# Stages of a node tile over seven steps, and SiLU as a tanh and one VectorE operation, in a graph layer with a mixture of experts

## The edit

A tile's stages are spread over seven steps: the lags grow from at most 4 to at most 7, the two `lift` stages stand in different quarters, `gate` comes between `turn_h` and `lift(0)`, and `up(0)` follows the `pairx` of the step before. One loop with bounds checks replaces the hand-written endings. The layer norm on VectorE is cut in two (`rows_in`, `rows_out`) with a bucket's `hot` between them, while GpSimd makes the inverse root. SiLU becomes Tanh of half the argument on ScalarE and `(tanh + 1) * u` on VectorE (`swish`); the factor one half is in the copy `turned_h`. The gate's result moves from bank 3 to the upper half of bank 4.

```diff
+DEPTH = 7
...
-        def stages(eng, bucket, stage, ending):
-
-
-
-            def step(i, half, part=4):
-                loop = not isinstance(i, int)
-                for q in range(part):
-                    bucket(i, 4 * half + q)
-                    for lag, run in stage[q]:
-                        if loop or 0 <= 2 * i + half - lag < NT:
+        def stages(bucket, stage, loop):
+
+
+
+            def step(n_, i, half):
+                for q in range(4):
+                    if n_ is None or 4 * n_ + q < PAIRS:
+                        bucket(i, 4 * half + q)
+                    for lag, run, over in stage[q]:
+                        if n_ is None or 0 <= n_ - lag < NT + over:
                             run(2 * i + half - lag, (half - lag) % 2)
 
-            for n_ in range(4):
-                step(n_ // 2, n_ % 2)
-            with eng.Fori(2, (PAIRS - 1) // RING) as i:
-                step(i, 0)
-                step(i, 1)
-            for n_ in range((PAIRS - 1) // RING * 2, NT - 1):
-                step(n_ // 2, n_ % 2)
-            step((NT - 1) // 2, (NT - 1) % 2, part=PAIRS - 4 * (NT - 1))
-            for run, t in ending:
-                run(t, t % 2)
+            for n_ in range(DEPTH // 2 * 2 + 2):
+                step(n_, n_ // 2, n_ % 2)
+            with loop(DEPTH // 2 + 1, (NT - 1) // 2) as i:
+                step(None, i, 0)
+                step(None, i, 1)
+            for n_ in range((NT - 1) // 2 * 2, NT + DEPTH):
+                step(n_, n_ // 2, n_ % 2)
...
-            choose(gp, lambda: roots(NT + 1), general)
+            choose(gp, lambda: roots(NT + 2), general)
...
-                act.activation(hs[par], u[par], ACT.Silu).then_inc(s["sil_out"], 1)
+                act.activation(hs[par], u[par], ACT.Tanh, scale=0.5).then_inc(s["tanh_out"], 1)
...
-                act.activation(ht[par], ps[5][:, 0:D].rearrange("p (k n) -> p k n", k=2), ACT.Copy).then_inc(s["th_sb"], 1)
+                act.activation(ht[par], ps[5][:, 0:D].rearrange("p (k n) -> p k n", k=2), ACT.Copy, scale=0.5).then_inc(s["th_sb"], 1)
...
-                stages(act, take_sums, (((1, squares(0)), (3, turned_x)), ((1, squares(1)), (2, turned_h)),
-                                        (), ((3, gelu(0)), (3, gelu(1)), (1, silu))),
-                       [(squares(0), NT - 1), (squares(1), NT - 1), (gelu(0), NT - 4), (gelu(1), NT - 4), (silu, NT - 2),
-                        (turned_x, NT - 3), (turned_h, NT - 2), (gelu(0), NT - 3), (gelu(1), NT - 3), (silu, NT - 1),
-                        (turned_x, NT - 2), (turned_h, NT - 1), (gelu(0), NT - 2), (gelu(1), NT - 2),
-                        (turned_x, NT - 1), (gelu(0), NT - 1), (gelu(1), NT - 1)])
+                stages(take_sums, (((2, squares(0), 0),), ((4, turned_h, 0), (6, gelu(0), 0)), ((2, squares(1), 0),),
+                                   ((3, silu, 0), (6, gelu(1), 0), (5, turned_x, 0))), act.Fori)
...
-            def n1(t, par, gates=3):
-
+            def n1(t, par):
                 pe.wait_ge(s["red_sb"], 2 * t + 2)
                 pe.wait_ge(s["n1_read"], t + 1)
-                pe.wait_ge(s["g_read"], t + 4 - gates)
...
+            def n2(t, par, alone=0):
                 pe.wait_ge(s["th_sb"], t + 1 + 1)
                 pe.wait_ge(s["y_read"], t + 1)
+                pe.wait_ge(s["g_read"], t + 1 + 2 * alone)
...
-            def gate(t, par, ahead=2):
-
+            def gate(t, par, alone=0):
                 pe.wait_ge(s["h_sb"], 2 * t + 2 + 2)
-                pe.wait_ge(s["n1_read"], (min(t + ahead, NT - 1) if isinstance(t, int) else t + ahead) + 1 + 1)
+                pe.wait_ge(s["y_read"], (min(t + 2, NT) if isinstance(t, int) else t + 2 - alone) + 1)
                 pe.wait_ge(s["g_read"], t + 3)
                 for m in range(HID // L):
-                    done = nc.tensor.matmul(ps[3][:, 0:NE], hh[:, m, :], wgs[:, m, :], start=(m == 0), stop=(m == HID // L - 1))
+                    done = nc.tensor.matmul(ps[4][:, D:D + NE], hh[:, m, :], wgs[:, m, :], start=(m == 0), stop=(m == HID // L - 1))
...
-                stages(pe, sums, (((1, up(0)), (3, turn_x), (4, gate)), ((1, up(1)), (2, turn_h)),
-                                  ((1, n1), (2, n2)), ((3, lift(0)), (3, lift(1)))),
-
-                       [(n1, NT - 2), (n2, NT - 3), (up(0), NT - 1), (up(1), NT - 1), (lift(0), NT - 4), (lift(1), NT - 4),
-                        (lambda t, par: n1(t, par, gates=4), NT - 1), (turn_x, NT - 3), (lambda t, par: gate(t, par, ahead=3), NT - 4),
-                        (turn_h, NT - 2), (n2, NT - 2), (lift(0), NT - 3), (lift(1), NT - 3),
-                        (turn_x, NT - 2), (gate, NT - 3), (turn_h, NT - 1), (n2, NT - 1), (lift(0), NT - 2), (lift(1), NT - 2),
-                        (turn_x, NT - 1), (gate, NT - 2), (lift(0), NT - 1), (lift(1), NT - 1), (gate, NT - 1)])
+                stages(sums, (((2, up(0), 0),), ((3, n1, 0), (4, turn_h, 0), (7, gate, 0), (6, lift(0), 0)),
+                              ((2, up(1), 0), (4, n2, 0)), ((6, lift(1), 0), (5, turn_x, 0))), pe.Fori)
...
-            def layer_norms(n_, h, f):
+
+            def rows_in(n_, h, f, g=None):
                 sm, k = s["ln_v"], 3 * n_
                 if h:
                     t, par = h
                     dve.wait_ge(s["n1_ps"], t + 1 + 2)
                     dve.wait_ge(s["sil_out"], t + 1)
                     dve.tensor_tensor(u[par], ps[3][:, 0:D], bn1[:, :], ALU.add).then_inc(s["n1_read"], 1)
+                if g:
+                    take_g(*g)
...
-                wait_apart(dve, sm, k + 3)
+
+            def rows_out(n_, h, f):
+                wait_apart(dve, s["ln_v"], 3 * n_ + 3)
...
-            def norm(t, par):
-                layer_norms(t, (t, par) if not isinstance(t, int) or t < NT else None,
-                            (t - 1, 1 - par) if not isinstance(t, int) or t > 0 else None)
+            def there(t, par):
+                return (t, par) if not isinstance(t, int) or 0 <= t < NT else None
+
+            def norm_in(t, par):
+                if not isinstance(t, int) or t < NT + 2:
+                    rows_in(t, there(t, par), there(t - 2, par), there(t - 4, par))
+                else:
+                    take_g(t - 4, par)
+
+            def norm_out(t, par):
+                rows_out(t, there(t, par), there(t - 2, par))
+
+            def swish(t, par):
+                dve.wait_ge(s["tanh_out"], t + 1)
+                dve.scalar_tensor_tensor(hs[par], hs[par], 1.0, u[par], ALU.add, ALU.mult).then_inc(s["sil_out"], 1)
 
             def take_g(t, par):
                 dve.wait_ge(s["g_ps"], t + 1 + 1)
-                dve.tensor_tensor(lg[:, bass.ds(t, 1), :], ps[3][:, 0:NE].unsqueeze(1), bgr[:, :].unsqueeze(1), ALU.add).then_inc(s["g_read"], 1)
+                dve.tensor_tensor(lg[:, bass.ds(t, 1), :], ps[4][:, D:D + NE].unsqueeze(1), bgr[:, :].unsqueeze(1), ALU.add).then_inc(s["g_read"], 1)
 
             def fused():
-                stages(dve, next_hot, (((1, pairx),), ((1, norms(0)), (4, take_g)), ((1, norms(1)),), ((1, norm),)),
-                       [(norms(1), NT - 2), (pairx, NT - 1), (norm, NT - 2), (norms(0), NT - 1), (norms(1), NT - 1),
-                        (norm, NT - 1), (take_g, NT - 4), (take_g, NT - 3), (norm, NT), (take_g, NT - 2), (take_g, NT - 1)])
+                stages(next_hot, (((1, pairx, 0), (4, swish, 0)), ((2, norms(0), 0),), ((3, norm_in, 4),), ((3, norm_out, 2), (2, norms(1), 0))), dve.Fori)
```

More of the change, by code:

```diff
@@ L248, in gnn_moe @@
             oh_w ohs_ready agg_ps agg_sb
-            nx_ready up_ps up_sb red_sb n1_ps n1_read ln_m ln_e ln_r ln_v hid_v sil_in sil_out th_ps th_sb y_ps y_read
+            nx_ready up_ps up_sb red_sb n1_ps n1_read ln_m ln_e ln_r ln_v hid_v sil_in tanh_out sil_out th_ps th_sb y_ps y_read
             xf_ready tx_ps tx_sb h_ps h_sb g_ps g_read
@@ L533, in _ @@
                           zeros.unsqueeze(1).broadcast_to([L, ZREPS, zcols])).then_inc(s["zfill"], 16)
-            for n_, k in (("agg_sb", 1), ("up_sb", 2), ("sil_out", 2), ("th_sb", 1), ("tx_sb", 1),
+            for n_, k in (("agg_sb", 1), ("up_sb", 2), ("sil_out", 2), ("th_sb", 1), ("tx_sb", 2),
                           ("h_sb", 2), ("mt_sb", 2), ("mh_sb", 2)):
@@ L816, in n1, with turn_h @@
                 done.then_inc(s["n1_ps"], 1)
-            def turn_h(t, par):
+            def turn_h(t, par, alone=0):
                 pe.wait_ge(s["sil_out"], t + 1 + 2)
-                pe.wait_ge(s["tx_sb"], t + 1)
+                pe.wait_ge(s["tx_sb"], t + 1 + alone)
                 turn(hs[par], 5).then_inc(s["th_ps"], 1)
-            def n2(t, par):
+            def n2(t, par, alone=0):
                 pe.wait_ge(s["th_sb"], t + 1 + 1)
                 pe.wait_ge(s["y_read"], t + 1)
+                pe.wait_ge(s["g_read"], t + 1 + 2 * alone)
                 for k in range(2):
@@ L837, in hidden, with turn_x @@
                 return done
-            def turn_x(t, par):
```

(19 more changed lines are left out.)

## The program it belongs to

```python
x = x + _L0_gnn_ref(_layernorm(x), edge_attr_64, edge_weight1, edge_attr3_5x1, edge_attr3_3x1, ..., dst, src)
x = x + _L0_ffn_ref(_layernorm(x)[None], W1, b1, Wg, bg, Wd, bd)[0]
# _L0_gnn_ref(x, ...):
_x = x @ W_down + b_down
l0_pair = _x[j] * rbf_r * factor_r
agg0 = segment_sum(l0_pair, i)                       # and agg1, aggh with 5 and 3 spherical factors
l0_node = _x * agg0 @ W_up0 + b_up0
l1_node = sum(square(_x[:, None, :] * agg1 @ W_up1), axis=1)   # lh_node likewise from aggh
node = concatenate([l0_node, l1_node, lh_node], axis=-1)
h = silu(_layernorm(node @ W_n1 + b_n1, ln_g, ln_b))
return h @ W_n2 + b_n2 + x
# _L0_ffn_ref(x, ...):
H = gelu(xf @ W1 + b1, approximate=False)
probs = softmax(H @ Wg + bg)
# each row: the largest probability times (H @ Wd[e] + bd[e]) of its expert e
```

## Baseline

| | |
|---|---|
| median of 3 runs | 1501.14 us (1497.85 to 1502.82) |
| the profiled execution | 1501.18 us, span 1499.4 us |
| PE busy (matmul) | 891.7 us, 59% |
| PEld busy (weight load) | 759.0 us, 51% |
| DVE busy (VectorE) | 635.2 us, 42% |
| ACT busy (ScalarE) | 424.0 us, 28% |
| POOL busy (GpSimd) | 498.7 us, 33% |
| mean granted TensorE clock | 0.719 of 2.4 GHz |

### Profiler output for the unedited kernel

How to read it: one execution, slowest core, us unless ns; L and a number is a source line. 1 busy time by engine, 2 the same in 40 slices (tenths; PEclk the granted TensorE clock), 3 DMA queues, 4 the chain that set the end, 5 groups by cost and what they waited for, 6 DMA issues and landing times.

```text
span 1499.4 us, 22573 instructions
## 1 busy us (share of the span) xinstructions
PE 891.7 (59%) x6746; PEld 759.0 (51%) x6747; DVE 635.2 (42%) x1683; ACT 424.0 (28%) x982; POOL 498.7 (33%) x535
## 2 busy tenths in 40 slices
PE   1615222222223222107899999999999850999997
PEld 1614212222122221105677777777777750899986
DVE  7608445554445544406555455545555330111111
ACT  0122211222112221101344334424443420344431
POOL 0006777777777777750000000000000015111111
PEclk9997555555555555556777677767777765999999
DMA  9997233332333322593111111111110615111110
GB/s 334 300 266 236 92 111 119 118 110 91 109 119 119 111 90 79 113 178 104 44 43 49 42 41 40 46 42 43 39 46 6 225 41 190 35 53 51 52 49 26
DMA packets 112764, 149.97 MB, mean 100 GB/s; under 512 B 28498, under 2 KB 75304, under 8 KB 112470
## 3 DMA queue, kind: packets, MB, share of 16 engines
q1 hardware_dynamic: 65414, 88.38, 19.1%
q10 hardware_dynamic: 30608, 35.58, 9.3%
q0 software_dynamic: 16704, 25.54, 5.1%
HBM read 90.93 MB, written 59.15 MB: 100 GB/s over the span
## 4 chain that ended last, share of the span: by engine, by line
PE 41%; POOL 26%; issue 18%; DVE 8%; DMA 4%; POOLq 1%; ACT 1%; DVEq 1%; SPq 0%; ACTq 0%
POOL sorted_edges L459 25%; PE bank L835 8%; PE bank L927 6%; PE bank L803 6%; PE bank L791 5%; PE bank L814 4%; PE bank L857 4%; DMA pair_table_parts<-arena 3%; PE bank L691 2%; PE bank L828 2%; DVE work L1196 1%; POOL r L478 1%; PE bank L707 1%; POOLq L459 1%; POOL v L476 1%
## 5 line engine op out<-in xcount | busy, mean ns | idle before, releaser
L459 POOL DMA_INDIRECT sorted_edges<-work x416 | 415.7, 999 | 246.6 <-issue 246.6
L757 PE MATMUL bank<-arena 128*128 128x64 bf16 x1248 | 74.6, 239 | 332.9 <-DVE work L1117 148.5
L757 PEld LDWEIGHTS bank<-arena 128*128 128x128 bf16 x1248 | 69.0, 129 | 337.3 <-ACT arena L556 148.0
L835 PE MATMUL bank<-work,w_sb 128*128 128x128 f32 x1728 | 210.5, 282 | 4.7 <-ACT work L663 2.9
L835 PEld LDWEIGHTS bank<-work,w_sb 128*128 128x128 f32 x1728 | 205.8, 197 | 12.0 <-issue 6.8
L476 POOL TENSOR_SCALAR v<-mv 128x2 f32<-128x2 f32 x26 | 10.2, 394 | 509.5 <-DVE mv L1236 478.1
L791 PE MATMUL bank<-work,arena 128*64 128x144 f32 x1176 | 129.3, 373 | 54.0 <-DVE work L1181 51.7
L626 ACT ACTIVATE work<-bank,b1c 128x128 f32<-128x128 f32 x432 | 118.9, 379 | 139.0 <-PE bank L835 138.9
L791 PEld LDWEIGHTS bank<-work,arena 128*64 128x64 f32 x1176 | 94.5, 178 | 76.0 <-issue 72.4
L803 PE MATMUL bank<-work,wup 64*128 64x64 f32 (+2 forms) x300 | 96.5, 474 | 38.2 <-DVE work L1196 37.0
L1181 DVE TENSOR_TENSOR work<-arena 128x864 f32<-128x864 f32 x98 | 103.7, 1058 | 33.6 <-PE bank L791 28.2
(11 more groups left out here) (172 smaller groups left out, 1279.6 us busy)
## 6 DMA issues: line engine op xcount, KB each, us to landing
arena<-in_dst_row SPq DMA_DIRECT2D x52, 512.0 KB, 5.6
sorted_edges<-arena ACTq DMA_DIRECT2D x1, 21756.0 KB, 82.5
arena<-sorted_edges SPq DMA_DIRECT2D x98, 222.0 KB, 2.5
arena<-in_edge_attr SPq DMA_DIRECT2D x26, 512.0 KB
sorted_tokens<-zeros_m ACTq DMA_DIRECT2D x1, 8481.0 KB, 52.0
arena<-in_L_ffn_Wd SPq DMA_DIRECT2D x8, 1024.0 KB, 11.9
work<-sorted_tokens SPq DMA_DIRECT2D x29, 257.0 KB, 2.6
sorted_edges<-work POOLq DMA_INDIRECT x416
```

Source lines behind the costliest of these rows:

```text
L459: gp.indirect_dma_start(out=srt[:, :], out_offset=bass.IndirectOffsetOnAxis(ap=posi[par][:, c:c + 1], axis=0), in_=rec[par][:, c, :], in_o ...
L757: done = nc.tensor.matmul(ps[5 + n % 2][:, t * P:(t + 1) * P], pick[n][:, t, :], xwin[n][:, j, :], start=(j == 0), stop=(j == 2))
L835: done = nc.tensor.matmul(out_[:, m * L:(m + 1) * L], w1_sb[:, k, (lo + m) * L:(lo + m + 1) * L], a[:, k, :], start=(k == 0), stop=(k == 1))
```

## Timing with the edit

The kernel now needs 10.3% less time.

| | before | after |
|---|---|---|
| median | 1501.47 us (1497.85 to 1502.82, 4 runs) | 1345.57 us (1341.43 to 1353.29, 4 runs) |
| ratio | | 0.897, 95% interval 0.892 to 0.902 |
| PE busy (matmul) | 891.7 us | 772.4 us |
| DVE busy | 635.2 us | 636.1 us |
| ACT busy | 424.0 us | 365.9 us |

The account below looks back on a forecast made before the run. The prediction took TensorE to set the pace, busy 47.01 of 50 us in full tiles. Its terms, 30 + 32 - 8 = 54 us less, gave 1447 us, range 1400 to 1492.

Parts of the forecast that it names:

- The wait for `pairx`: TensorE's wait for VectorE's `pairx` before the first `up` goes: 24 tiles at about 1.3 us net, 30 us less.
- The table loads and the new VectorE operation off the path: ScalarE's table loads and VectorE's new operation do not set the time, as both engines have over 40% to spare.
- The clock: TensorE's granted clock in tiles rises to about 0.83 from 0.76; a tile some 1.3 us shorter, 32 us in all.
- The end of the node tiles: More tiles unfinished at the last bucket sum lengthen the 39.6 us end, partly offset by shorter first steps: 8 us more.
- The way to the other side: Split `lift` leaves no dense stretch to restore TensorE's clock: 0.66, 22.1 us a tile, about 1538 us; slower given 0.11.

## Review

### Why the time fell by three times what was forecast

**The main cause.** TensorE's clock is granted at 2.4 GHz through all full tiles, where it was at 1.2 GHz for half of the time (granted clock 1.00 for 0.75 from 750 to 1000 us), and TensorE never waits there. A tile takes 14.65 us for 21.3 on average; 5.2 us of that are the clock and 1.5 us the lost waits. Over the 24.5 steps from the first bucket sum to the last that would be 164 us, 127 by the clock and 36 by the waits. A longer end, less what shorter first steps give back, takes about 12 us of it, and the node tiles became 152 us shorter. The two profiled executions differ by 148 us in all (the one after is the slowest of its four), the medians by 156. Which property of the stages holds or loses the clock was not tested, only their order.

**The wait for `pairx`: right.** The forecast took it as 30 us. Before, TensorE was not busy for 17.2 us of 250, 1.5 us a tile, 36 us in all; in the changed kernel it is busy for 250.00 of 250. With nothing but `up(0)` put behind `turn_x` and `gate` in the old kernel, so that most of the wait is filled (245.2 us busy), the kernel took 1463.3 us, 37.6 us less; about 27 us of that are the idle time.

**The table loads and the new VectorE operation off the path: right.** With Silu put back and all else as changed the kernel took 1348.8 us for 1345.6, with overlapping intervals, though 46 loads of 1.28 us ran on ScalarE among the tiles.

**The clock: the step that failed.** The forecast said "a better clock, about 0.83 for 0.76", 1.3 us a tile and 32 us in all. It measured 1.00, 5.2 us a tile, about 127 us: the direction was right, the term four times too small. The forecast left the clock at 1.2 GHz for 0.34 of the time, where the new order leaves it there for none of it in full tiles; its figure of 0.83 was worked out from no row, and no row of the kernel before shows what the clock does in an order that has dense matmuls (`n1`, `n2`, `lift`) between the sparse ones (bucket sums, `up`, `gate`). The runs show the mechanism from both sides. In the changed kernel, with `gate` moved behind `up(0)`, TensorE is still busy without a break in the profile, and the clock falls to 0.94 (1367.2 us); with `up(1)` added to that row it is 0.90 (1394.3 us). In the old kernel, where both `up`s, `gate` and three bucket sums follow each other, it is 0.77 even with most of the wait filled. So a row of bucket sums, `up` and `gate` loses the clock although TensorE is busy, and the change keeps it by putting `n1`, `lift(0)`, `n2` and `lift(1)` between them. A wait loses it too: with a wait of 2.1 us put back ahead of `up(0)` in the new order the kernel took 1445.8 us, about 50 of the added 100 us by the wait itself and the rest by a clock of 0.88.

**Why the order alone was not enough in four steps.** In the old kernel of four steps, with the wait filled and `lift(0)` moved in between the two `up`s, the clock rose from 0.77 to 0.84 and the time stayed at 1461.4 us, because TensorE then waited for VectorE and ScalarE (busy 229.8 us of 250 for 245.2). That the seven steps are what takes these waits away, by giving each result longer to arrive before TensorE asks for it, is argued from this and from the changed kernel, where there are none; no run took the depth, or the layer norm cut in two, back by itself. What kept this run at 0.84 may be the waits, or the bucket sum, `turn_x`, `gate` and `up(0)` that still follow each other there; the two are not separated.

**The end of the node tiles: about right, somewhat too small.** The forecast took 8 us for more unfinished tiles at the last bucket sum, less shorter first steps. In the profiled runs the time from the last bucket sum to the end of the last `gate` grew by 19 us, from 52 us (1169.6 to 1221.8) to 72 us (1002.0 to 1073.6). The time from the first bucket sum to the last fell from 492 to 321 us, by 171; 24.5 steps of 6.7 us less are 164 of these, so about 7 us come back in the first steps, which have fewer stages. The net is about 12 us.

**The way to the other side** (the split `lift` would leave no dense stretch long enough to bring the clock back, 1538 us) did not come: in steady tiles the clock never falls, and so need not come back. Where it was made to fall in the new order, by `gate` moved behind `up(0)`, it was soon back: `n1` took 2.88 us in place of 1.56 and `turn_h` 0.64 in place of 0.38, but the `lift(0)` behind them 2.14 us, close to its 1.95 to 2.05, and the bucket sum after that 0.96 us.

### What to carry to other kernels

Where TensorE is busy all the time and its granted clock is still below 1.00, look at the order: try dense matmuls between the sparse ones before removing work, since the whole stage is paid at the clock. Then check that the faster TensorE does not outrun the engines that feed it; here a deeper software pipeline went with that slack, at the price of a longer end (19 us), of which the shorter first steps return about 7. Shortening an engine with time to spare (59 us of table loads) was worth nothing that could be measured.

### What the runs showed of the hardware

- The clock falls without any wait that the profile shows. With `gate` moved behind `up(0)` in the changed kernel, TensorE was busy for 250.00 us of 250 and its mean granted clock was still 0.94. The Trainium skill's page "TensorE: Matmul & The Clock Gate" (section "HAM oscillation — how this bites in real kernels") puts the fall down to idle gaps of TensorE, in its example waits for DMA of some 3 to 5 us. The run with the wait put back agrees in kind, at a shorter gap (a 1.91 us wait, then a bucket sum of 1.71 us); the run with the gate moved differs, and there the measurement decides: the clock fell with no gap between TensorE's stages in the profile, which models the ends of matmuls, so that short gaps inside a stage may not show.
- Only two levels are seen: a bucket sum takes 0.96 or 1.71 us, and one of 1.04 us (in the old kernel with the wait filled) straddles a change. The same page (section "Part 1: The HAM clock gate") has these two levels, 1.2 and 2.4 GHz, for an idle and a busy TensorE, and the trace agrees on the levels.
- Tanh and Gelu alternate on ScalarE without a table load (in the changed kernel one load, at 742.25 us, from 640 us to the last Gelu of the node tiles at 1069.97 us), where Silu and Gelu cost two of 1.28 us a tile (46 loads in 400 us with Silu put back).
